# Second batch's q work placed anew, q transfers shared by two queues, and result rows of 2 KB in a two-layer attention and expert kernel

## The diff under test

- Layer 0, batch 1: projection, rotation and GpSimd's addition go to step -9.5, the high half to -7.5, the low half to -5.5, all between batch 0's maxima.
- Layer 1, batch 1: statistics go from step -20 to -18.9 and normalise from -19 to -18.8, behind batch 0's halves.
- Layer 1, batch 0: the eight q transfers of the second copy are issued by ScalarE, the other eight by SyncE.
- Dummy matmuls at step -12.5 of layer 1: 3 instead of 12.
- The two stores of dummy rows move on ScalarE from step -5 to step 20 of layer 0.
- Rows of `expert_out` are numbered so that partition p holds four neighbouring rows: a result load moves 2 KB in one piece per partition instead of four of 512 bytes.
- At the end GpSimd adds the first result of batches 1 and 3; VectorE adds the second.

```diff
+ADDED_BY_POOL = [1, 3]
...
-    (0, 1): {"scatter1": 41, "scatter2": 41, "scatter3": 41},
+    (0, 1): {"project": -9.5, "rotate": -9.5, "add_q": -9.5, "high": -7.5, "low": -5.5, "scatter1": 41, "scatter2": 41, "scatter3": 41},
...
-    (1, 1): {"high": -5, "low": -5},
+    (1, 1): {"stats": -18.9, "power": -18.9, "normalise": -18.8, "high": -5, "low": -5},
...
+DUMMY_AT = 20
...
-        (1, -31): 20, (1, -19.9): 16, (1, -12.5): 12, (1, LAST + 13.9): 5, (1, LAST + 15.9): 16, (1, LAST + 17.9): 13, (1, LAST + 23): 46}
+        (1, -31): 20, (1, -19.9): 16, (1, -12.5): 3, (1, LAST + 13.9): 5, (1, LAST + 15.9): 16, (1, LAST + 17.9): 13, (1, LAST + 23): 46}
...
-                        for c in range(2):
+                        for c in range(1 if n == NB else 2):
...
-                        src = expert_out[l][c * TOKENS + b * SEQ:c * TOKENS + (b + 1) * SEQ, :].rearrange("(t p) d -> p t d", p=P)
+                        src = expert_out[l][c * TOKENS + b * SEQ:c * TOKENS + (b + 1) * SEQ, :].rearrange("(p t) d -> p (t d)", p=P)
...
-                        sp.dma_start(yin[c][b].rearrange("p (t c) -> p t c", c=D), src).then_inc(y_ld[l][b][c], 16)
+                        sp.dma_start(yin[c][b], src).then_inc(y_ld[l][b][c], 16)
...
+            for b in ADDED_BY_POOL:
+                dst = x[:, b * TPB:(b + 1) * TPB, :].rearrange("p t c -> p (t c)")
+                pool.wait_ge(y_ld[1][b][0], 16)
+                nc.gpsimd.tensor_tensor(dst, dst, yin[0][b], ALU.add).then_inc(first_added, 1)
...
+            def spread_q(n):
+
+                for g in range(GROUPS):
+                    for half, ready in enumerate((qh_ok, ql_ok)):
+                        if g == 0:
+                            act.wait_ge(ready, n + 1)
+                        rows = 64 + 32 * half
+                        act.dma_start(qs[n % 3][rows:rows + 32, g, :].bitcast(F32), qhl[half][32 * g:32 * g + 32, :].bitcast(F32)).then_inc(qspread[n % 3][g], 16)
...
+                    if l == 0 and k == DUMMY_AT:
                         dummy_rows()
...
                         high_q(n0 + b)
+                        if l and b == 0:
+                            spread_q(n0)
...
+                shared = l == 1 and b in ADDED_BY_POOL
+                if shared:
+                    dve.wait_ge(first_added, ADDED_BY_POOL.index(b) + 1)
+                for c in range(1 if shared else 0, CHOICES[l]):
...
-    token = np.arange(P)[:, None] + P * np.arange(NT)[None, :]
-    ids = np.stack([token, token + TOKENS], 1).astype(np.int32)
+    result = TPB * np.arange(P)[:, None] + (SEQ * (np.arange(NT) // TPB) + np.arange(NT) % TPB)[None, :]
+    ids = np.stack([result, result + TOKENS], 1).astype(np.int32)
```

More of the change, by code:

```diff
@@ L327, in two_layers @@
         y_ld = [[[sem(f"y_ld{l}_{b}_{c}") for c in range(CHOICES[l])] for b in range(NB)] for l in range(LAYERS)]
-        x_ok, o_put = sem("x_ok"), sem("o_put")
+        x_ok, o_put, first_added = sem("x_ok"), sem("o_put"), sem("first_added")
         block = ctx.enter_context(nc.Block())
@@ L1331, in add_results @@
                 dst = xs(b).rearrange("p t c -> p (t c)")
-                for c in range(CHOICES[l]):
+                shared = l == 1 and b in ADDED_BY_POOL
+                if shared:
+                    dve.wait_ge(first_added, ADDED_BY_POOL.index(b) + 1)
+                for c in range(1 if shared else 0, CHOICES[l]):
                     dve.wait_ge(y_ld[l][b][c], 16)
```

## What the kernel has to compute

```python
x = x + tanh(g_xattn[0]) * L0_xattn(layernorm(x), ctx)   # 16 heads of 8, rotary q and k, 77 keys
x = x + tanh(g_ffn[0])   * L0_ffn(layernorm(x))          # 8 experts, top 1, relu, hidden 256
x = x + tanh(g_xattn[1]) * L1_xattn(layernorm(x), ctx, ctx, mask)   # biases, mask, no rotary
x = x + tanh(g_ffn[1])   * L1_ffn(layernorm(x))          # 8 experts, top 2, silu(gate) * up
```

## The kernel as it stood

| what | value |
|---|---|
| median of 3 runs | 411.18 us (409.9 to 411.57) |
| profiled execution | 411.17 us, span 409.4 us |
| PE (TensorE) busy | 333.9 us, 82% |
| DVE (VectorE) busy | 256.7 us, 63% |
| ACT (ScalarE) busy | 167.3 us, 41% |
| POOL (GpSimd) busy | 155.5 us, 38% |
| mean granted TensorE clock | 0.912 of full speed |
| 128 q transfers (`qs<-qhl`) | 64 KB each, 2.0 us to landing |
| 8 + 4 result loads (`yin`, `probs` from `expert_out`) | 256 KB each, 4.4 and 5.0 us to landing |

### Profiler output for the unedited kernel

How to read it: one execution, slowest core, us unless ns; L and a number is a source line. 1 busy time by engine, 2 the same in 40 slices (tenths; PEclk the granted TensorE clock), 3 DMA queues, 4 the chain that set the end, 5 groups by cost and what they waited for, 6 DMA issues and landing times. The chain is left out here.

```text
span 409.4 us, 7069 instructions
## 1 busy us (share of the span) xinstructions
PE 333.9 (82%) x2094; PEld 229.1 (56%) x2094; DVE 256.7 (63%) x909; ACT 167.3 (41%) x368; POOL 155.5 (38%) x175
## 2 busy tenths in 40 slices
PE   6659899898986879873879999999968869999920
PEld 2238555554445469741357565754444369999910
DVE  3747776877548827633486668775375317777825
ACT  2422255544542338710103463535411137877700
POOL 3223221216415307761102102047657705666640
PEclk9967899999999769987897999999989969999985
DMA  7535034440000323303223354401001422333218
GB/s 244 191 84 143 4 83 150 105 136 22 20 7 22 85 52 97 89 19 104 65 58 83 82 178 98 160 15 41 26 33 47 98 59 69 89 85 91 71 57 265
DMA packets 32741, 35.06 MB, mean 86 GB/s; under 512 B 6313, under 2 KB 23214, under 8 KB 32704
## 3 DMA queue, kind: packets, MB, share of 16 engines
q1 hardware_dynamic: 27600, 27.58, 24.3%
q0 software_dynamic: 3520, 6.35, 4.6%
q10 hardware_dynamic: 1584, 0.67, 0.7%
HBM read 17.60 MB, written 9.50 MB: 66 GB/s over the span
## 5 line engine op out<-in xcount | busy, mean ns | idle before, releaser
L533 POOL DMA_INDIRECT expert_out<-yo,rows_at x62 | 61.0, 984 | 47.7 <-DVE yo L1311 40.7
L602 ACT ACTIVATE probs<-ps_s 103x512 f32<-103x512 f32 (+1 forms) x96 | 56.3, 597 | 55.7 <-PE ps_s L852 54.7
L517 POOL DMA_INDIRECT routed<-pay,slot x48 | 48.2, 1004 | 57.9 <-DVE slot L1264 46.9
L1143 DVE TENSOR_REDUCE negm<-ps_a 128x4 f32<-128x308 f32 x128 | 54.4, 471 | 20.5 <-PE ps_a L832 19.1
L958 PE MATMUL ps_d<-ones 128*128 128x512 bf16 x184 | 48.2, 420 | 4.6 <-POOL rows_at L472 3.0
L851 PE MATMUL ps_s<-qs,ks 128*103 128x512 f32 (+1 forms) x96 | 45.8, 477 | 2.0 <-ACT augT L595 1.2
L832 PE MATMUL ps_a<-ks,qs 128*128 128x308 f32 x128 | 40.5, 355 | 5.9 <-DVE negm L1143 5.6
L689 ACT ACTIVATE probs<-fws 128x512 f32 (+1 forms) x62 | 33.6, 548 | 17.8 <-DVE meta L1287 13.3
L852 PE MATMUL ps_s<-augT,aug 128*103 128x512 f32 (+1 forms) x96 | 38.7, 403 | 0.0
L477 POOL TENSOR_SCALAR ve<-mv 128x4 f32<-128x4 f32 x16 | 4.1, 257 | 89.3 <-DVE mv L1091 89.3
L958 PEld LDWEIGHTS ps_d<-ones 128*128 128x128 bf16 x184 | 19.4, 108 | 29.8 <-issue 9.4
(11 more groups left out here) (179 smaller groups left out, 626.7 us busy)
## 6 DMA issues: line engine op xcount, KB each, us to landing
qs<-qhl SPq DMA_DIRECT2D x128, 64.0 KB, 2.0
fws<-f_in SPq DMA_DIRECT2D x8, 384.0 KB, 4.6
fws<-f_in SPq DMA_DIRECT2D x8, 321.0 KB, 4.1
xt<-routed SPq DMA_DIRECT2D x32, 65.0 KB, 1.8
yin<-expert_out SPq DMA_DIRECT2D x8, 256.0 KB, 4.4
probs<-routed SPq DMA_DIRECT2D x30, 65.0 KB, 1.8
x<-x_in SPq DMA_DIRECT2D x4, 256.0 KB, 7.5
probs<-expert_out SPq DMA_DIRECT2D x4, 256.0 KB, 5.0
```

What stands on the lines that cost most here:

```text
L517: pool.indirect_dma_start(out=routed[l], out_offset=bass.IndirectOffsetOnAxis(ap=slot[c][:, t:t + 1], axis=0), in_=pay[c][:, t, :], in_off ...
L533: pool.indirect_dma_start(out=expert_out[l], out_offset=bass.IndirectOffsetOnAxis(ap=rows_at[j % SHORT][:, :], axis=0), in_=yo[j % SHORT][ ...
L602: nc.scalar.activation(probs[0:KSIZE[j], s, :], ps_s[(NS * n + s) % SCORE_BANKS][0:KSIZE[j], :], ACT.Exp, scale=SCALE).then_inc(exp_ok, 1)
L1143: nc.vector.tensor_reduce(negm[:, i, g * HPG:(g + 1) * HPG], a[:, 0:GK].rearrange("p (h k) -> p h k", h=HPG), AX.X, ALU.max, negate=True). ...
```

## Forecast, written ahead of the run

Waits over several engines bound the fronts, busy TensorE the attention behind. Gains of 3.5 + 1.2 + 1.9 - 0.3 + 0.2 = 6.5 us, 6.0 kept, gave 405.2 us, 8 times in 10 within 402.2 to 409.0.

## Measured

New time over old: 1.0096, so slower.

The changed kernel took 414.75 us (median of 4 runs, 413.06 to 415.49) against 410.54 us for the kernel before on the same chip: ratio 1.0096, 95% interval 1.0054 to 1.0139. It is slower by about 1%.

A forecast was written before the change was run, and what follows sets the result against it.

The forecast's parts named there:

- The forecast's way to the other side: Attention: fewer dummies leave TensorE partly at 1.2 GHz and the early gain drains into later waits, 413 us; slower given 0.05.
- giving two additions to GpSimd: End of the kernel: GpSimd's slower addition for batch 3 gives back 0.3 us.
- Layer 0's front: Before layer 0's first score tile: batch 1's work between batch 0's maxima ends them near 31.7, minus 3.5 us.
- TensorE mostly idle in the fronts: Before each layer's first score tile: waits over several engines set the pace, with TensorE mostly idle.
- Layer 1's front: Before layer 1's first score tile: fewer dummy matmuls, later statistics and shared transfers together give minus 1.2 us.
- shared transfers: Layer 1's front: sharing brings the last q transfer group before 205 instead of 208.8 us.
- given back: Layer 1's front: batch 1's statistics now come behind low of batch 0, giving back about 0.7 us.
- the 1.9 us for the dummies: Layer 1's front: nine fewer dummy matmuls ahead of the maxima save about 1.9 us.
- 2 KB rows: End of the kernel: result loads hold the adds at 236 GB/s against 350; 2 KB rows give minus 1.9 us.
- layer 0's first load: Layer 0's first result load gains 0.2 us.
- a gain made in layer 0's front reached the end: Attention behind the fronts: TensorE is busy 11.73 of 12.00 us, so time won in a front reaches the end.

## Looking back

### Why the prediction was wrong

The forecast was 405.2 us, faster with a chance of 0.87; the kernel took 414.75 us and is slower than before, because two additions on GpSimd moved that engine's closing DRAIN behind everything else. The forecast's way to the other side, 413 us, came near the number by luck: it was TensorE at 1.2 GHz through part of attention, but TensorE ran the same program in the kernel with the additions back on VectorE, and that one took 407.10 us.

**The step that failed: giving two additions to GpSimd was priced at 0.3 us, the longer time of one addition.** It cost 7.65 us. With these two additions back on VectorE and all else as changed, the kernel took 407.10 us, 0.9908 of before; with only the additions put into the kernel before, it took 417.65 us, 1.0155 of before. The longer way through the adds is the small part: with an addition of 1.26 us in place of 0.69 and VectorE waiting for it, the stretch from the first load's issue to the last add took 10.52 us instead of 9.39. The large part, 6.1 us, is a wait at the very end. The block ends on each engine with a DRAIN, and GpSimd's takes until 9.1 us after its last instruction ended. In the kernel before that instruction was the last scatter (an indirect DMA that writes result rows to `expert_out`), ended at 395.08, so the DRAIN lay under the result loads and adds and was over at 404.2, when the last store was still to come. The addition for batch 3 ended at 403.81 and put the DRAIN's end at 412.9, 6.3 us after SyncE had its last store's landing. The profile before held the number (a DRAIN of 11457 ns on GpSimd's queue), but it stands neither among the busy times nor in the chain that ended last, and the forecast has no term for it.

The Trainium skill, page "VectorE: DVE Perf Modes", section "The DRAIN you can't avoid", says that the DRAINs of the preamble and postamble take a constant 12 ns or so on all five engines. In the changed kernel's trace the DRAINs at the start took 7 to 10 ns on four engines and 173 ns on GpSimd. Those that close the block took 7 ns on SyncE, but 412 on ScalarE, 608 on TensorE, 730 on VectorE and 10382 on GpSimd. They stand at a line of the kernel, so they need not be the ones that the page means; for the end of this kernel the measured times decide.

**The mechanism, as far as it is shown.** A memset of 128x4 elements in the additions' place, 0.1 us long and waiting for the same load, made the kernel 5.0 us slower than without it (412.07 against 407.10), so it is not the size of the work. With an explicit drain directly behind the last scatter and the same late memset, the kernel took 405.79 us (0.9894 of before, against 1.0016 without the explicit drain) and the closing DRAIN 0.17 us. So the long DRAIN settles something that GpSimd's work up to the last scatter leaves behind, and is paid once. That the 110 indirect DMAs that GpSimd issued leave it, and not other work, is the likely reading (behind memsets alone the DRAIN at the start took 173 ns), but no run has the one without the other, and what the DRAIN does in these 9 us no run shows.

**Layer 0's front: the reordering works, and its size depends on TensorE's clock.** Moving the second batch's projection and q halves between the first batch's maxima was priced at 3.5 us; alone in the kernel before it brought 2.7 us (408.08 against 410.80), with an interval from 0.8 to 3.7 us, so 3.5 is not excluded. The maxima began at 22.76 us, where the forecast had "near 22". In the changed kernel's profiled execution they ended at 33.54 us, not 31.7. Six kernels with this placement were profiled: in four the maxima ended between 31.65 and 31.94, as forecast, and in two at 32.98 and 33.54. What differs is the clock: the four projection products among the maxima took 3.4 us in these two and just under 2.0 in the four others. The sum left out that TensorE can stand at 1.2 GHz in this stretch. The Trainium skill, page "TensorE: Matmul & The Clock Gate", section "What's actually happening", says that the slow level is the default and activity releases it. The trace agrees in so far as the granted clock is 0.50 from 17 to 27 us behind 2.3 us without a matmul (14.49 to 16.79). With the placement alone the same front was at 0.50 from 18 to 21 us and at 1.00 behind it, and why the level came back so much sooner there no run shows. The forecast also called TensorE mostly idle in the fronts; before, it was busy for 7.85 of the 15 us from 15 to 30 us, dummy matmuls included.

**Layer 1's front: no gain.** Forecast was minus 1.2 us, from nine dummy matmuls fewer and shared transfers. The lead was 2.07 us when the first result load of layer 0 was issued, and 1.76 when batch 0's score operand was copied (215.94 before, 214.18 after). Batch 1's normalise came 1.2 us earlier instead of 2.07, as its statistics now stand behind the low half; that is 0.9 us given back, where the forecast had 0.7. The term that failed is the 1.9 us for the dummies: from the start of batch 1's projection to the first maximum it took 3.73 us instead of 4.03, because the projection took 2.08 us instead of 1.12, at the 1.2 GHz level. TensorE had done only four transposes in the 3.8 us since the earlier dummies ended at 197.45; before, this gap was 2.4 us. All five profiled kernels with the new front show the slower projection (1.69 to 2.08 us), and all three with the old one 1.12 us. No run separates the later statistics from the fewer dummies. The shared transfers did what was forecast (high of batch 1 at 204.27 instead of 208.82), but the low half still waited for its turn behind fourteen of batch 0's maxima, so this moved nothing.

**The end: nearly nothing in the times.** 2 KB rows were priced at 1.9 us, and 0.2 us more for layer 0's first load. SyncE's stall did go, and the trace has 0.9 us less from the first load to the last add, but with all adds on VectorE the kernel with 512-byte rows took 406.94 us, no more than the 407.10 with 2 KB. Layer 0's first load took as long as before (2.64 us from issue to the first add, 2.62 before). The price rested on a comparison that does not hold: the 236 GB/s stood in one stretch, 400 to 402 us, around the stall, while the same 512-byte loads moved 320 GB/s from 398 to 400 us, hardly less than the 350 at the start, where other and larger transfers ran too. After the change the DMA engines are busy for 0.88 to 1.01 of each 2 us from 396 to 404 us, which would leave a faster issue little room, but no run tests that.

**What was right:** a gain made in layer 0's front reached the end. The lead of 2.07 us at the layer boundary was 2.34 at layer 1's result loads, and the placement alone made the kernel faster. Without the additions the change is worth 4.0 us (407.10 against 411.09, inside the forecast range of 402.2 to 409.0), where the forecast without its GpSimd term had 6.8. Of these 4.0 us, 2.7 are layer 0's placement; the other 1.3 lie within the intervals of the two ratios, and no run assigns them.

### What to carry to other kernels

An engine that is idle at the end is not free: look at what the end of the block does on it, above all the DRAIN of GpSimd in a kernel with indirect DMAs like this one, and ask which instruction it waits for. Let GpSimd finish early, or drain it directly behind its last indirect DMA: here that hid an 11.45 us DRAIN under the result loads, and a late memset then cost nothing that shows. And read the whole last stretch of a trace, with the instructions that are not counted as busy: a gain upstream is worth nothing if another engine then ends last.

### What the runs showed of the hardware that was not expected

- In this kernel, whose GpSimd issues 110 indirect DMAs, its closing DRAIN takes until 9.1 us after its last instruction, whatever that is: a scatter, an addition of 1.26 us or a memset of 0.1 us. It does so even if the indirect DMAs had long landed: in the changed kernel the last scatter landed at 393.9 us, the DRAIN began at 402.5 and still took 10.38. Behind an explicit drain the next took 0.17 us.
- The granted clock of a front differs between executions of nearly the same program: from 20 to 25 us it was between 0.50 and 0.90 of full speed in the six profiled kernels with the new placement in layer 0. The time of the kernel goes with the mean granted clock: of the ten runs of that placement alone, the five from 405.99 to 407.13 us had 0.923 to 0.928, and the five from 409.03 to 411.03 us had 0.908 to 0.919. That this front decides it is not shown.
